# Giving all eight second-layer spreads of the third tile's rows to GpSimd, with four factor loads issued in the columns before

### What does this kernel compute?

```python
def layer(x, w, qw1, qw2, kw1, kw2, qdd, kdd):        # the q factors go by t, the k factors by s
    ret = einsum('BGMTS,GMN->BGNTS', x, w + eye)
    hq = einsum('BGMTS,BTGIM->BGITS', x, qw1)
    ret = ret + einsum('BGITS,BTGIM->BGMTS', hq, qw2)
    hk = einsum('BGMTS,BSGIM->BGITS', x, kw1)
    ret = ret + einsum('BGITS,BSGIM->BGMTS', hk, kw2)
    return ret + x * qdd[t] + x * kdd[s]
out = layer(layer(x, *layer0), *layer1)
```

### What was edited?

`spreader` gives a `q1` spread to GpSimd when (tile, step) is at or after `POOL_FROM`. That was step 5 of tile 2 and is now step 0 of tile 2; the steps 0 to 4 were ScalarE's. The factor loads of the last four items of the second set (items 12 to 15 of 16) were issued in the rows of tile 2, each ahead of a load of x for tile 3. They are now issued in the columns of tile 1, one each after the store of chunk 9, 10, 11 and 12 of the 16.

```diff
-POOL_FROM = (2, 5)
+POOL_FROM = (2, 0)
+LATE_CHUNK = 9
...
                         if tile == 1:
                             load_factors(sp, "pool", own_items + 3 + n)
-                        if tile == 2 and own_items + 3 + free + n < len(items["pool"]):
-                            load_factors(sp, "pool", own_items + 3 + free + n)
                         load_x(tile + 1, coming[n], coming[n - 1] if n else None)
...
                     if n >= 2 and tile < LAST and n - 2 < CHUNKS - free:
                         sp.wait_ge(*evac_wait((tile, "k1", CHUNK_GROUPS * (n + 1))))
                         load_x(tile + 1, coming[free + n - 2])
+                    i = own_items + 3 + free + n - LATE_CHUNK
+                    if tile == 1 and n >= LATE_CHUNK and i < len(items["pool"]):
+                        load_factors(sp, "pool", i)
```

### What does the profiler show before the change?

One profiled execution on the slowest core, in us unless ns is written; L12 is line 12 of the kernel. 1 busy time (PEld: TensorE's weight loads), 2 busy tenths in 40 slices (PEclk: granted clock), 3 DMA queues, 4 the chain that ended last, 5 costly groups with the idle time before them and its releaser, 6 DMA issues.

```text
span 386.7 us, 18723 instructions; the slowest of 8 cores (381.3 to 386.7 us)
## 1 busy us (share of the span) xinstructions
PE 334.0 (86%) x8504; PEld 318.2 (82%) x8504; DVE 260.0 (67%) x349; ACT 224.7 (58%) x466; POOL 126.0 (33%) x144
## 2 busy tenths in 40 slices
PE   8889998889966797989994898999987998999991
PEld 8778897888856797979884897898876998889991
DVE  4598379864754769684774586884774897846672
ACT  1344569857754558686775466757774645564330
POOL 0357688871000066476400006840000233410000
PEclk9999999999998989899999899999998999999997
DMA  5999966654999966676799986543899045536998
GB/s 136 292 271 312 282 198 171 149 152 134 248 298 282 267 157 176 170 171 175 225 316 301 266 225 188 173 135 112 226 299 278 27 113 118 130 86 154 244 267 210
DMA packets 77806, 78.65 MB, mean 203 GB/s; under 512 B 8096, under 2 KB 73632, under 8 KB 77728
## 3 DMA queue, kind: packets, MB, share of 16 engines
q1 hardware_dynamic: 77728, 77.46, 72.4%
HBM read 43.89 MB, written 33.55 MB: 200 GB/s over the span
## 4 chain that ended last, share of the span: by engine, by line
PE 63%; issue 11%; DMA 10%; ACT 7%; POOL 3%; DVE 2%; SPq 2%; POOLq 0%; DVEq 0%
PE prod L639 56%; ACT ring_swap L543 5%; DMA outer<-x_tiles 5%; DMA pool_factors<-q_factors 5%; PE prod L590 4%; PE prod L611 2%; PE own_table L590 1%; DMA pool_factors<-k_factors 1%; ACT inner L556 1%; SPq L387 1%; POOL pool_factors L326 1%; SPq L354 1%; ACT outer L556 1%; DVE ring_own L496 1%; POOL pool_factors L328 1%
## 5 line engine op out<-in xcount | busy, mean ns | idle before, releaser
L639 PE MATMUL prod<-outer,ring_own 64*64 64x128 f32 x4096 | 270.3, 280 | 20.5 <-issue 15.8
L639 PE MATMUL prod<-inner,ring_swap 64*64 64x128 f32 x4096 | 268.5, 280 | 15.7 <-issue 15.5
L639 PEld LDWEIGHTS prod<-outer,ring_own 64*64 64x64 f32 x4096 | 258.6, 187 | 28.2 <-issue 24.6
L639 PEld LDWEIGHTS prod<-inner,ring_swap 64*64 64x64 f32 x4096 | 256.9, 187 | 20.4 <-issue 19.3
L527 DVE TENSOR_TENSOR outer<-prod,outer 128x512 f32<-128x512 f32 x128 | 87.3, 689 | 71.5 <-PE prod L639 71.1
L556 ACT ACTIVATE inner<-prod 128x512 f32<-128x512 f32 x128 | 77.2, 604 | 78.8 <-PE prod L639 78.6
L556 ACT ACTIVATE outer<-prod 128x512 f32<-128x512 f32 x128 | 75.5, 597 | 54.2 <-PE prod L639 54.0
L527 DVE TENSOR_TENSOR inner<-prod,inner 128x512 f32<-128x512 f32 x128 | 84.9, 686 | 29.3 <-PE prod L639 28.3
L326 POOL TENSOR_TENSOR pool_factors<-pool_factors 128x512 f32<-128x512 f32 x31 | 33.3, 1076 | 89.8 <-DMA pool_factors<-q_factors 86.4
L543 ACT ACTIVATE ring_swap<-prod,same_e 128x256 f32<-128x256 f32 x128 | 53.2, 483 | 14.3 <-PE prod L639 14.3
L496 DVE TENSOR_TENSOR ring_own<-own_table,same_e 128x1024 f32<-128x1024 f32 x32 | 38.9, 1216 | 10.2 <-PE prod L639 8.3
(11 more groups left out here) (25 smaller groups left out, 34.9 us busy)
## 6 DMA issues: line engine op xcount, KB each, us to landing
outer<-x_tiles SPq DMA_DIRECT2D x64, 512.0 KB, 6.3
out_tiles<-outer SPq DMA_DIRECT2D x128, 256.0 KB, 5.1
pool_factors<-q_factors SPq DMA_DIRECT2D x28, 280.0 KB, 5.9
outer<-q_factors SPq DMA_DIRECT2D x4, 280.0 KB, 11.6
pool_factors<-k_factors SPq DMA_DIRECT2D x6, 140.0 KB, 5.2
outer<-k_factors SPq DMA_DIRECT2D x2, 140.0 KB, 4.2
base_sb<-base SPq DMA_DIRECT2D x2, 8.0 KB, 2.6
```

Source lines behind the costliest of these rows:

```text
L639: last = pe.matmul(prod[there * HALF:(there + 1) * HALF, bank(*group), j, :], ring[stream][rows, at % RINGS, :, :, one - first_matrix(tile ...
```

### How long did it take before?

| what | before |
|---|---|
| time, median of 3 runs | 389.65 us (389.15 to 391.39) |
| time of the profiled execution | 388.51 us |
| its span, slowest core | 386.7 us (the eight cores: 381.3 to 386.7) |
| TensorE matmul busy | 334.0 us, 86% |
| VectorE busy | 260.0 us, 67% |
| ScalarE busy | 224.7 us, 58% |
| GpSimd busy | 126.0 us, 33% |
| DMA | 78.65 MB, mean 203 GB/s |
| chain that ended last | TensorE 63%, issue 11%, DMA 10%, ScalarE 7%, GpSimd 3%, VectorE 2% |

### What was expected?

TensorE was taken to set the end where the change acts, with ScalarE's spreads hidden beside it. From 389.65 us, a 5.1 us stall plus 0.9 us of clock minus 0.7 us given back made 394.9 us, range 391.6 to 398.0 us.

### What happened to the run time?

The edit cost 1.3% of the run time.

The changed kernel took 393.52 us (median of 5 runs) against 389.15 us before (5 runs on the same chip). The ratio is 1.0128, with a 95% interval of 1.0079 to 1.0178: about 5.0 us slower.

What follows compares the result with a forecast made beforehand.

Steps and rivals of the forecast that it cites:

- The order as the cause: GpSimd's first tile 2 spread stands behind all sixteen items of the second set, though TensorE needs it when the rows start.
- When the spread is ready: Before tile 2's rows, GpSimd's four last items end near 232.5 us and its 1.90 us spread near 234.4 us.
- The item's time: On GpSimd, ahead of its first tile 2 spread, four items run at one per 3.64 us.
- the fourth load adds nothing: In tile 1's columns, the last moved factor load waits for item 12, near 221.7 us, and lands near 227.5 us.
- The start: In tile 1's columns, the first moved load goes out near 212 us and lands 5 to 8 us later, near 218 us.
- The stall: TensorE waits about 5.1 us at the start of tile 2's rows, from near 229.3 us, for GpSimd's first spread.
- The clock: The pause ahead of tile 2's rows may lower TensorE's clock, at an estimated cost of 0.9 us more.
- What comes back: After the pause in tile 2, earlier ring slots give back perhaps 0.7 us.
- Earlier ring slots afterwards give back perhaps 0.7 us: After TensorE's pause in tile 2, ring slots available earlier recover perhaps 0.7 us of the lost time.
- The columns absorb nothing: Tile 2's columns are paced from their own start, so they absorb none of the delay.
- The sum: For the whole kernel, 389.65 + 5.1 + 0.9 - 0.7 = 394.95, say 394.9 us.
- The way to end not slower: Around tile 2's rows, instant load, 4 us wait, over 3 us back: 390.5 us; chance of within 0.5% was 0.11.

### Why was the prediction right?

The main cause: GpSimd works in order, and its first spread for tile 2 stood behind its last four table items (the builds of row matrices, 3.6 us each), whose results that spread does not read. TensorE needed the spread at the first product of layer 1 in tile 2's rows, and waited: on all eight cores it resumed 0.1 us after the end of that spread, after 5.9 us of idle time in the mean. The mean gap ahead of ScalarE's first drain of those products grew from 3.0 to 9.9 us. With the same loads and the same spreads, but the first four spreads placed between the items, the gap was 3.4 us and the kernel took 0.996 (0.991 to 1.0009) of the time before, where the change took 1.0128 (1.0079 to 1.0178).

- **The order as the cause** was right: the prediction said that the first spread stands behind all sixteen items. Two other readings were excluded by runs. The four factor loads moved alone gave a ratio of 0.9998 (0.996 to 1.0036). GpSimd's spreads themselves are no cause: all eight, placed between the items, gave the 0.996 above, and those from step 2 on, behind the items, gave 1.0013 (0.9982 to 1.0043), both with the loads moved.
- **When the spread is ready** was forecast as 234.4 us and was 238.1 us on the slowest core. The item's time was right (3.6 us, four in a row), and so was the claim that the fourth load adds nothing. The start was late: the first load went out at 213.79 us, not near 212, and was used 8.2 us later, above the 5 to 8 us taken. The DMA engines were full there (share 1.06), which is the likely reason; no run isolates it. The stall was forecast as 5.1 us, and TensorE's idle time was 5.9 us in the mean of the cores and 6.3 us on the slowest.
- **The clock** was put at 0.9 us and cost about twice that. The granted clock was 0.77 in the stretch with the pause and 0.89 in the next (1.00 in both before), part of the time at the level of 1.2 GHz instead of 2.4 GHz. On the slowest core TensorE's rows came every 0.21 us from 238.22 to 242.1 us and then every 0.11 us, so about 1.9 us were lost. About 1.0 us of it lies ahead of the first drain, which came 2.07 us after the first product (240.29 - 238.22) where 1.06 us was the time before (230.37 - 229.31); that 1.0 us is the rest of the gap's growth of 6.9 us. About 1.0 us lies behind it: the first drains came 1.71 and 1.05 us apart and then 0.88 us.
- **What comes back** was put at 0.7 us and was 2.9 us: the rows of tile 2 took 35.4 us instead of 38.3 us, the slow clock's 1.0 us included. The step that failed is "Earlier ring slots afterwards give back perhaps 0.7 us": the term was mis-sized, and its reason was too narrow, as 2.4 us came back in a kernel without a stall. With the loads alone out of the rows they took 36.8 us, with columns that were 2.5 us longer; with GpSimd's spreads between the items and no stall, 35.9 us. These are single profiled executions, so the split is an indication.
- **The columns absorb nothing** held for the columns of tile 2: with the four loads left in the rows, the first drain came 22.5 us later, the rows gave back 3.5 us, and the kernel was 19.2 us slower. What was missed is the columns of tile 1, which grew by 1.5 us in the changed kernel and by 2.5 us with the loads moved alone.
- **The sum** of 394.9 us is 5.25 us above the time before, and 1.28%, or 5.0 us, was measured. That closeness is in part luck. The stall (5.9 us), the clock (1.9 us) and the columns (1.5 us, forecast as nothing) came to 3.3 us more than forecast, and against them stood a give-back that was larger by about as much: 2.9 us net, or near 3.9 us without the clock's share, where 0.7 us was forecast.
- **The way to end not slower**, a load that lands at once, a stall of 4 us and over 3 us back because ScalarE's spreads had made the first steps of the rows long, did not come about. Close to 3 us did come back, but the load took 8.2 us to its use, the stall was not 4 us, and of what came back only 0.9 us (36.8 to 35.9 us) can be laid to taking spreads from ScalarE, an indication too.

The Trainium skill, in TensorE: Matmul & The Clock Gate, "Step-by-step: what each phase is for", says that "PE is the *only* engine that reorders". The traces agree for GpSimd: the ring slot of the first spread was free early, as ScalarE began to fill it at 223.56 us in the kernel before, and yet GpSimd started that spread only at 236.23 us, as its last item ended (235.52 + 0.76). The same page, in "What's actually happening", puts the clock of a busy array at 2.4 GHz and of an idle one at 1.2 GHz. This case agrees: in the kernel with all eight spreads moved and the loads left in the rows TensorE was idle from 230 to 250 us, and the granted clock was 0.53 in the first half of that and 0.50 in the second.

### What carries over to other kernels?

An engine's queue is a part of the schedule. Before giving work to an idle engine, list what stands ahead of it in that engine's order, and date the last of that by load, landing and service time, against the time at which the first new result is needed. If the work is needed early, put it between the older items, or leave the first steps where they were. And look at what the helper engine did before: ScalarE was not the limit, and freeing it (224.7 to 218.0 us busy) won nothing clear of the noise: without the stall the kernel took 0.996 of the time before, with an interval that reaches 1.

### What did the runs show of the hardware?

GpSimd's spread of 128x1024 took 1897 ns, where VectorE's of the same size took 1216 ns, a factor of 1.56; the kernels without the stall show that this was short enough to hide behind steps of some 4.5 us (35.9 us over 8 steps). A factor load of 280 KB landed in 5.0 us before (one load, issued after the stores) and in a median of 7.2 us when four were issued among the stores (8.2 us to use for the first). TensorE's granted clock fell to 0.50 in a pause of over 20 us, and stood at 0.78 in the 10 us in which work resumed. After a pause of 6.3 us its products still came at half rate for 3.9 us.
